# Early fusion block: tanh of the LSTM cell and the decoder's scan operand in SBUF in place of PSUM

### What does this kernel compute?

```python
def step(carry, xw):
    h, c = carry
    z = xw + h @ U
    i, f, g, o = jnp.split(z, 4, axis=-1)
    i = jax.nn.sigmoid(i); f = jax.nn.sigmoid(f)
    g = jnp.tanh(g);       o = jax.nn.sigmoid(o)
    c = f * c + i * g
    h = o * jnp.tanh(c)
    return ((h, c), h)

h_fwd = _lstm(x @ Wf + bf, Uf, reverse=False)      # encoder, 192 steps
h_bwd = _lstm(x @ Wb + bb, Ub, reverse=True)       # encoder, 192 steps
latent = jnp.concatenate([h_fwd, h_bwd], axis=-1)
rep = jnp.broadcast_to(latent[:, None, :], (x.shape[0], x.shape[1], 2 * H))
dec = _lstm(rep @ Wd + bd, Ud, return_sequences=True)   # decoder, 192 steps
return dec @ Wo + bo
```

### What was edited?

Two SBUF tiles of float32 are added. The tanh of the cell (both encoder directions) and the decoder's triples of zero, output gate and tanh of the cell are kept in them, where before they were columns of the PSUM tile `p_x0`. The decoder's `dec_o` and `dec_tc` are every third column of `dec_mul`. Nothing else differs.

```diff
         dec_out = sb("dec_out", [128, 3 * B], F16)
+        tanh_c = sb("tanh_c", [128, 2 * B])
+        mul_state = sb("mul_state", [128, 3 * B])
         zc = sb("zc", [128, 32])
...
-        tc = [p_x0[:, B * (1 + d):B * (2 + d)] for d in range(2)]
-        dec_mul = p_x[0][:, 2 * B:5 * B]
+        tc = [tanh_c[:, B * d:B * d + B] for d in range(2)]
+        dec_mul = mul_state[:, :]
```

### Where does the old version spend its time?

How to read it: one execution, slowest core, us unless ns; L and a number is a source line. 1 busy time by engine, 2 the same in 40 slices (tenths; PEclk the granted TensorE clock), 3 DMA queues, 4 the chain that set the end, 5 groups by cost and what they waited for, 6 DMA issues and landing times.

```text
span 711.5 us, 29259 instructions
## 1 busy us (share of the span) xinstructions
PE 554.8 (78%) x10362; PEld 459.8 (65%) x10362; DVE 505.7 (71%) x3823; ACT 308.6 (43%) x1942; POOL 79.3 (11%) x275
## 2 busy tenths in 40 slices
PE   6998999878888888888886577777777777777774
PEld 5766878767777777777765455555555555555553
DVE  5787898997777877777776556555655555555667
ACT  3676554555555555555553233333333333333331
POOL 7674011000000000000000010011011011011000
PEclk9997555555555555555555555555555555555555
DMA  8990000000000000000000000000000000000000
GB/s 334 393 398 14 3 4 2 4 3 4 2 1 0 0 0 0 0 0 0 0 2 2 2 1 1 0 0 0 0 0 0 0 0 0 0 0 0 1 1 24
DMA packets 5844, 21.34 MB, mean 30 GB/s; under 512 B 2641, under 2 KB 2771, under 8 KB 3734
## 3 DMA queue, kind: packets, MB, share of 16 engines
q1 hardware_dynamic: 4214, 19.79, 7.1%
q0 software_dynamic: 768, 0.53, 0.3%
q10 hardware_dynamic: 800, 0.20, 0.1%
HBM read 19.99 MB, written 0.39 MB: 29 GB/s over the span
## 4 chain that ended last, share of the span: by engine, by line
DVE 35%; PE 33%; ACT 17%; issue 8%; POOL 5%; DMA 1%; DVEq 0%; ACTq 0%; POOLq 0%
PE zA L518 17%; ACT p_x L1114 11%; DVE prod L1496 8%; DVE G L1502 8%; DVE ha L1515 6%; ACT G L1106 6%; PE p_a L518 5%; DVE H L1516 4%; DVE hb L1521 4%; PE p_b L518 3%; PE p_x L518 3%; DVE dec_sub L1527 2%; POOL emb L407 2%; PE p_t L518 2%; PE p_small L518 2%
## 5 line engine op out<-in xcount | busy, mean ns | idle before, releaser
L1114 ACT ACTIVATE p_x<-G 128x8 f32<-128x8 f32 x576 | 104.1, 181 | 218.0 <-DVE G L1502 218.0
L1496 DVE SCALAR_TENSOR_TENSOR prod<-G 128x16 f32<-128x16 f32 x576 | 101.2, 176 | 75.1 <-ACT G L1106 72.3
L1106 ACT ACTIVATE G<-zA 128x24 f32<-128x24 f32 x384 | 73.1, 190 | 142.6 <-PE zA L518 141.9
L1515 DVE TENSOR_TENSOR ha<-osc,p_x 128x8 f16<-128x8 f32 x384 | 62.3, 162 | 50.2 <-ACT p_x L1114 48.1
L1502 DVE SCALAR_TENSOR_TENSOR G<-prod 128x8 f32<-128x8 f32 x576 | 96.0, 167 | 0.0
L518 PE MATMUL zA<-dec_sub,Ua 128*128 128x8 f16 x576 | 56.8, 175 | 47.5 <-DVE dec_sub L1527 47.2
L518 PEld LDWEIGHTS zA<-dec_sub,Ua 128*128 128x128 f16 x576 | 40.5, 104 | 75.0 <-DVE dec_sub L1527 73.8
L518 PE MATMUL zA<-ha,Ua 128*128 128x8 f16 x573 | 56.6, 175 | 24.9 <-DVE ha L1515 22.9
L518 PE MATMUL p_a<-ha,Ua 128*128 128x8 f16 x573 | 56.4, 174 | 22.8 <-DVE ha L1515 21.6
L518 PE MATMUL zA<-zcs,ident 128*128 128x24 f16 x384 | 44.3, 192 | 37.6 <-ACT G L1106 36.6
L1527 DVE TENSOR_TENSOR dec_sub<-osc,p_x 128x8 f16<-128x8 f32 x192 | 32.5, 169 | 47.3 <-ACT p_x L1114 47.3
(11 more groups left out here) (311 smaller groups left out, 1945.0 us busy)
## 6 DMA issues: line engine op xcount, KB each, us to landing
X<-xg SPq DMA_DIRECT2D x8, 1024.0 KB, 12.7
XT<-xt SPq DMA_DIRECT2D x8, 1024.0 KB, 14.2
ca<-packa SPq DMA_DIRECT2D x2, 512.0 KB, 15.0
ca<-packa SPq DMA_DIRECT2D x1, 768.0 KB, 15.2
ca<-packa SPq DMA_DIRECT2D x1, 264.5 KB, 3.0
emb<-table,hidx POOLq DMA_INDIRECT x16, 6.3
ca<-packa SPq DMA_DIRECT2D x1, 221.5 KB, 15.3
out<-fin SPq DMA_DIRECT2D x2, 96.0 KB, 1.9
```

Source lines behind the costliest of these rows:

```text
L1106: act.activation(G[d][:, par, 1:4, :], z_bank[d][:, zp * 3 * B:(zp + 1) * 3 * B].rearrange("p (g b) -> p g b", g=3), ACT.Tanh, scale=Z_ACT ...
L1114: act.activation(tc[d] if out is None else out, G[d][:, 1 - par, 0, :], ACT.Tanh, scale=0.5).then_inc(L["tanhc"][d], 1)
L1496: v.scalar_tensor_tensor(prod[d][:, :, :], G[d][:, par, 2:4, :], 1.0, G[d][:, par, 0:2, :], ALU.add, ALU.mult).then_inc(L["prod"][d], 1)
L1515: v.tensor_tensor(ha[d][:, :], osc[d][:, :], tc[d], ALU.mult).then_inc(L["ha"][d], 1)
```

### How fast was the old version?

| | |
|---|---|
| median of 3 runs | 713.45 us (713.27 to 715.03) |
| the profiled execution, its own time | 713.28 us |
| its span | 711.5 us |
| PE busy | 554.8 us (78%) |
| VectorE (DVE) busy | 505.7 us (71%) |
| ScalarE (ACT) busy | 308.6 us (43%) |
| chain of waits, by engine | DVE 35%, PE 33%, ACT 17%, issue 8% |
| tanh of the cell, L1114 | 576 times, mean 181 ns |
| encoder's high product, L1515 | 384 times, mean 162 ns |

### Faster or slower?

New time over old: 1.0162, so slower.

The kernel became slower: 725.19 us median (724.78 to 726.58, 4 runs) against 713.36 us (713.17 to 715.03, 4 runs), a ratio of 1.0162 with a 95% interval of 1.0143 to 1.018.

What follows compares the result with a forecast made beforehand. The prediction took two latency chains of tiny instructions as the bound. With nothing for ScalarE or the handover and +1.5 us for VectorE's reads, it forecast 715.0 us, range 711.5 to 719.0 us.

Steps and rivals of the forecast that it cites:

- What bounds the kernel: Encoder and decoder recurrences, 192 steps each: both are latency chains of tiny instructions, with the tanh of the cell on them.
- ScalarE pays nothing: ScalarE's moved writes: no cost expected, as the output-gate tanh took 173 ns to PSUM (decoder) or SBUF (encoder).
- The handover stays: Decoder step, from the tanh to the VectorE product: the 0.02 us of issue should not change.
- VectorE's reads: State product and scan: 0 to 6 ns each, at most 4.6 us in all, of which a third was taken, +1.5 us.
- the slack that the prediction gave it: VectorE's scaling of the gate: 6 ns more from SBUF, but with slack before the tanh of the cell is ready.
- The way to a slower result: VectorE: every product and scan pays the slower SBUF read in full, giving 718.0 us; chance of slower 0.38.

### Why was the prediction wrong?

**The measured outcome and its cause.** The change made the kernel 11.8 us slower, 725.19 us in place of 713.36 us, because the tanh of the cell now has both its source and its destination in SBUF, and that form of the ScalarE instruction is slower: 208 ns in the encoder and 213 ns in the decoder, in place of 181 ns from SBUF to PSUM. With ScalarE's writes alone moved to SBUF the kernel took 723.49 us, and with VectorE's reads alone moved it took 715.01 us, against 713.19 us for the kernel before in the same comparison. With the decoder's tanh reading its argument from PSUM and still writing SBUF, the tanh took 181 ns and the kernel 719.72 us, where a control with the same extra VectorE instruction, but the argument in SBUF, took 725.0 us.

**What bounds the kernel: right.** The prediction took both recurrences for latency chains of tiny instructions with the tanh of the cell on the path. The decoder shows it: its step grew by (313.9 - 307.0) us / 192 = 36 ns, as much as the 32 ns of the tanh and the 4 ns of the state product behind it.

**ScalarE pays nothing: the step that failed.** The prediction gave ScalarE's moved writes no cost. It read this off the output gate's tanh, which took 173 ns to PSUM and 173 ns to SBUF. Both of those read their argument from PSUM. The tanh of the cell reads SBUF. The comparison thus held the source fixed at the wrong memory, and its result was carried over as if the source did not matter. It does: in the decoder the tanh of the cell took 181 ns from SBUF to PSUM, 181 ns from PSUM to SBUF, and 213 ns from SBUF to SBUF. So the destination is worth 32 ns with the argument in SBUF, and 0 to 3 ns for the output gate's tanh with the argument in PSUM (173 ns against 173 to 176 ns). No run has the tanh of the cell from PSUM to PSUM; the output gate's tanh, which follows another tanh without an idle gap, stands for that pair.

No row of the kernel before had an 8-column tanh from SBUF to SBUF, but a hint of the price stood in two wider instructions of the same shape in that kernel's decoder, lines L1136 and L1139 (count, duration ns min/median/max, first and last start in us):

```profile
L1136 ACT ACTIVATE usq<-p_b x12: 367/368/384, 426.5 to 701.7; 128x256 f32<-128x256 f32 x12
```

```profile
L1139 ACT ACTIVATE uth<-uin x12: 399/400/417, 429.7 to 702.6; 128x256 f32<-128x256 f32 x12
```

The first, a square, goes from PSUM to SBUF, the second, a tanh, from SBUF to SBUF; they differ by 32 ns, as much as the decoder's tanh of the cell grew by. Their functions differ too, so they are a hint and no proof.

The Trainium skill bears on this in "VectorE: DVE Perf Modes", in the section on the TRN2 errata: it has a table in which ScalarE's fixed cost is 224 cycles from SBUF to SBUF and 172 cycles from PSUM to SBUF. At the 1.2 GHz of that table this is an estimate of 43 ns between the two; the runs agree in direction, with 32 ns. "ScalarE: Activation LUTs", in its step-by-step section, says that PSUM is the faster destination for ScalarE; the trace agrees for a source in SBUF (181 against 208 and 213 ns) and hardly for a source in PSUM (173 against 173 to 176 ns for the output gate).

**The handover stays: right.** The prediction expected no change in the time from the end of the tanh to the start of the product on VectorE; it was 0.02 us before and after.

**VectorE's reads: each within its bounds, their sum not settled.** The prediction gave each moved read 0 to 6 ns and took +1.5 us in all. With only the reads moved the state product of the encoder took 3 ns more, that of the decoder 5 ns more, the scan nothing, and the kernel 1.8 us (715.01 against 713.19 us). In the profiled executions of that run and of the kernel before, the encoder and the decoder together differ by only 0.5 us, and the whole change costs them 2.4 us more than the writes alone. That the +1.5 us came near the 1.8 us may thus be in part luck. The scaling of the gate had the slack that the prediction gave it: it took 165 ns in place of 159 ns in the decoder, and the forming of the cell, the next instruction on VectorE, started about 0.12 us after it in both kernels. As the sum had no term for the tanh, it ended at 715.0 us, and the range at 719.0 us.

**The way to a slower result named the wrong engine.** It let every VectorE read pay in full and came to 718.0 us. The measured slowdown came in the main from ScalarE.

**What the encoder hides.** A full encoder step of both directions got 4.3 us / 192 = 22 ns longer, while each direction's tanh got 27 ns longer and its product 4 ns. Averaged over the timeline from 150 to 370 us, VectorE's high product starts 28 ns later behind the start of the tanh than before (244 against 216 ns), but its next product of gates follows the start of the high product after 185 ns in place of 199 ns, probably because the gates of the other direction, for which it used to wait, are there sooner relative to it. So part of the loss was probably taken from a wait that was there before; no run tested it.

### What carries over to other kernels?

Price an instruction by the pair of memories that it reads and writes, not by its destination with the source left open: before a row is taken as a price, see that its operands lie where those of the changed instruction will lie. In a recurrence of tiny ScalarE instructions, try to keep at least one end of each in PSUM. Here either end brought the tanh to 181 ns, 27 to 32 ns less than with both ends in SBUF (the source in PSUM was run in the decoder alone); a source in PSUM cost the VectorE instruction that writes it 8 ns, and VectorE's readers hardly noticed where their operand was (3 to 5 ns). An engine that is busy for 43% of the span can carry most of a slowdown, if its instruction is a link of the chain.

### What did the runs show of the hardware?

What an 8-column tanh on ScalarE took depended on the pair of its two ends: 181 ns with either end in PSUM, and with both ends in SBUF 208 ns (encoder, contiguous) and 213 ns (decoder, every third column); whether the stride makes these 5 ns was not tested. At 256 columns and with the destination in SBUF, a square from PSUM took 368 ns and a tanh from SBUF 400 ns, again 32 ns apart. VectorE paid a little more for SBUF as well: 165 ns against 159 ns for the one-operand scaling of the gate, and 4 to 5 ns more for the decoder's product with both operands in SBUF in place of one in each. A cell written to PSUM cost VectorE 174 ns, to SBUF 166 ns.
